# Moving the gate's integer rounding from VectorE and ScalarE to Pool, and taking the up maxima in one run, in an eight-core attention and feed-forward kernel

### Which function is being tuned?

```python
def act_qdq(x):
    qmax = 32767.0
    scale = jnp.maximum(jnp.max(jnp.abs(x)) / qmax, 1e-12)
    return jnp.clip(jnp.round(x / scale), -qmax - 1.0, qmax) * scale
def fixed_qdq_u16(x):
    return jnp.clip(jnp.round(x * 65536.0), 0.0, 65535.0) / 65536.0

x = act_qdq(layernorm(x))
up = act_qdq(x @ lpbq_dequant(w_up).T)
gate = act_qdq(x @ lpbq_dequant(w_gate).T)
sig = fixed_qdq_u16(jax.nn.sigmoid(gate))
gate = act_qdq(gate * sig)
o = act_qdq(gate * up)
return o @ lpbq_dequant(w_down).T
```

### What was edited?

Before, VectorE made the integers of gate chunk 0 and ScalarE those of chunks 1 and 2. After it, ScalarE makes those of chunk 0 and Pool those of chunks 1 and 2: Pool multiplies by the inverse scale and adds 1.5 * 2^23 in fp32, so that the low 16 bits of each word are the rounded integer, and ScalarE's sigmoid reads these halves with a stride of two. VectorE now takes the five up maxima that are left in one run and the up tensor's global maximum right behind, where they stood between the products before. The numbers of constant matmuls around them change from 24 and 13 to 6 and 24, with a wait for ScalarE's last copy of a gate tile between the two.

```diff
-            gq, gq_abs = early("gq", [P, FC0, T], i16), early("gq_abs", [P, FC0, T], i16)
+            gq, gq_abs = early("gq", [P, T], i16), early("gq_abs", [P, FC0, T], i16)
+            gq_wide = early("gq_wide", [P, FC0 - 1, T])
...
-        WARM = {"first loads": 18, "second layer norm": (4, 4), "token integers": 7, "up scale": 24,
-                "quantisation": {2: 13, 3: 22, 4: 6}, "attention layer norm": 9,
+        WARM = {"first loads": 18, "second layer norm": (4, 4), "token integers": 7, "up scale": 6,
+                "quantisation": {2: 24, 3: 22, 4: 6}, "attention layer norm": 9,
...
+            pool.wait_ge(raw_ready, NT)
+            pool.wait_ge(inv_ready, 1)
+            for c in range(1, FC0):
+                g.tensor_scalar(gq_wide[:, c - 1, :], g_raw[:, c, :], qs[:, 1, 1:2], MAGIC, ALU.mult, ALU.add
+                                ).then_inc(gq_pool, 1)
...
             keep_clock_up(7, WARM["up scale"])
+            pe.wait_ge(raw_ready, NT)
             for k in range(2, 5):
                 spread_max(k)
                 keep_clock_up(TILE_BANKS[NT - 1], WARM["quantisation"][k])
...
             def gate_integers(c):
-                af(gq[:, c, :], g_raw[:, c, :], ACT.Copy, scale=qs[:, 1, 1:2]).then_inc(gq_act, 1)
+
+                return gq[:, :] if c == 0 else gq_wide[:, c - 1, :].bitcast(i16).rearrange("p (t k) -> p t k", k=2)[:, :, 0]
...
             def gate_sigmoid(c):
-                act.wait_ge(gq_dve if c == 0 else gq_act, 1 if c == 0 else c)
+                act.wait_ge(gq_act if c == 0 else gq_pool, 1 if c == 0 else c)
                 if c == 0:
                     act.wait_ge(sg_ready, 1)
-                af(act3[:, c, :], gq[:, c, :], ACT.Sigmoid, scale=qs[:, 1, 2:3]).then_inc(sig_ready, 1)
+                af(act3[:, c, :], gate_integers(c), ACT.Sigmoid, scale=qs[:, 1, 2:3]).then_inc(sig_ready, 1)
             act.wait_ge(raw_ready, NT)
             act.wait_ge(inv_ready, 1)
-            gate_abs(0)
-            gate_sigmoid(0)
-            gate_integers(1)
-            gate_sigmoid(1)
-            gate_abs(1)
-            gate_integers(2)
-            gate_sigmoid(2)
-            gate_abs(2)
+            af(gq[:, :], g_raw[:, 0, :], ACT.Copy, scale=qs[:, 1, 1:2]).then_inc(gq_act, 1)
+            for c in range(FC0):
+                gate_sigmoid(c)
+                gate_abs(c)
...
-            dve.wait_ge(raw_ready, 2)
-            to_integers(gq[:, 0, :], g_raw[:, 0, :], 1).then_inc(gq_dve, 1)
             v.tensor_scalar(sg, qs[:, 1, 0:1], sx, None, ALU.mult).then_inc(sg_ready, 1)
...
-            raw_maximum(NT + 1)
-            raw_maximum(NT + 2)
+            for j in range(NT + 1, 2 * NT):
+                raw_maximum(j)
             dve.wait_ge(dve_done, n)
             guard(3, FC0, qs[:, 1, 3:4], SIG_STEPS)
-            product(0, sigmoid_steps(0))
-            raw_maximum(NT + 3)
-            raw_maximum(NT + 4)
-            n = sigmoid_steps(1)
-            raw_maximum(NT + 5)
             dve.wait_ge(raw_max, 2 * NT)
             join_max(2, NT)
-            product(1, n)
+            n = sigmoid_steps(0)
             global_max(2).then_inc(inv_ready, 1)
+            product(0, n)
+            product(1, sigmoid_steps(1))
             product(2, sigmoid_steps(2))
```

More of the change, by code:

```diff
@@ L149, in xattn_ffn_two_layers @@
         u_own_ready, sg_ready = sem("u_own_ready"), sem("sg_ready")
-        gq_dve, gq_act, gabs_ready, sig_ready, uq_ready, pq_dve, pq_act = (
-            sem("gq_dve"), sem("gq_act"), sem("gabs_ready"), sem("sig_ready"), sem("uq_ready"), sem("pq_dve"), sem("pq_act"))
+        gq_pool, gq_act, gabs_ready, sig_ready, uq_ready, pq_dve, pq_act = (
+            sem("gq_pool"), sem("gq_act"), sem("gabs_ready"), sem("sig_ready"), sem("uq_ready"), sem("pq_dve"), sem("pq_act"))
         p_ready, sgn_g_ready, sgn_ready, o_ready, down_ps = (sem("p_ready"), sem("sgn_g_ready"), sem("sgn_ready"),
```

### What did one profiled run look like?

One profiled execution on the slowest core, in us unless ns is written; L12 is line 12 of the kernel. 1 busy time (PEld: TensorE's weight loads), 2 busy tenths in 40 slices (PEclk: granted clock), 3 DMA queues, 4 the chain that ended last, 5 costly groups with the idle time before them and its releaser, 6 DMA issues.

```text
span 114.2 us, 1903 instructions; the slowest of 8 cores (111.7 to 114.2 us)
## 1 busy us (share of the span) xinstructions
PE 103.8 (91%) x692; PEld 88.6 (78%) x692; DVE 82.1 (72%) x231; ACT 66.6 (58%) x135; POOL 18.9 (17%) x34
## 2 busy tenths in 40 slices
PE   5947999979799999998889999999999988999991
PEld 5934678869588999897867667777778577999990
DVE  5869377898999999899716939976766764383432
ACT  5004379765986999995015259786462820765740
POOL 7042005920196000000034400000000001100000
PEclk9999599999999999999999999999999999999999
DMA  3999999999400000000000000000000000000000
GB/s 66 199 303 341 275 318 344 333 353 329 165 0 6 3 0 0 0 0 6 0 0 3 0 0 0 0 6 0 0 0 0 0 0 0 6 0 0 0 0 23
DMA packets 1704, 8.78 MB, mean 77 GB/s; under 512 B 192, under 2 KB 576, under 8 KB 1312
## 3 DMA queue, kind: packets, MB, share of 16 engines
q1 hardware_dynamic: 1552, 8.61, 24.4%
q10 hardware_dynamic: 144, 0.07, 0.2%
HBM read 8.61 MB, written 0.07 MB: 76 GB/s over the span
## 4 chain that ended last, share of the span: by engine, by line
PE 54%; DVE 21%; ACT 7%; DMA 6%; issue 5%; POOL 4%; SPq 1%; DVEq 0%; ACTq 0%
PE ps L582 7%; PE ps L590 6%; DMA ctxT<-ctxT_dram 6%; DVE max_cols L1072 4%; PE ps L305 4%; PE ps L521 3%; PE ps L522 3%; PE ps L523 3%; DVE act L1000 3%; PE ps L512 3%; PE ps L513 3%; PE ps L514 3%; POOL xs L268 2%; PE ps L436 2%; PE ps L533 2%
## 5 line engine op out<-in xcount | busy, mean ns | idle before, releaser
L305 PE MATMUL ps<-ones 128*128 128x128 f32 x244 | 30.5, 283 | 1.3 <-POOL minus_half L240 1.3
L305 PEld LDWEIGHTS ps<-ones 128*128 128x128 f32 x244 | 29.6, 200 | 1.4 <-POOL minus_half L240 1.3
L782 ACT ACTIVATE E<-ps 128x512 f32<-128x512 f32 x16 | 9.7, 605 | 7.3 <-PE ps L514 6.7
L1081 DVE TENSOR_TENSOR P_lo<-E,P_hi 128x512 fp32r<-128x512 f32 x16 | 10.9, 688 | 4.1 <-ACT P_hi L784 3.9
L249 POOL TENSOR_TENSOR rstd<-mv,minus_half 128x4 f32<-128x4 f32 (+1 forms) x4 | 3.2, 794 | 55.9 <-DVE mv L819 55.9
L796 ACT ACTIVATE hid<-ps,small 128x128 f32<-128x128 f32 x32 | 9.1, 370 | 4.4 <-PE ps L582 4.4
L1072 DVE TENSOR_REDUCE max_cols<-ps 128x1 fp32r<-128x1024 f32 x8 | 9.4, 1216 | 2.8 <-PE ps L478 2.8
L582 PE MATMUL ps<-x4T,w 128*128 128x128 f32 x64 | 8.6, 278 | 0.4 <-ACT x4T L792 0.4
L590 PE MATMUL ps<-w,hid 128*128 128x128 f32 x64 | 8.3, 275 | 0.0
L582 PEld LDWEIGHTS ps<-x4T,w 128*128 128x128 f32 x64 | 7.8, 192 | 0.6 <-ACT x4T L792 0.6
L976 DVE TENSOR_REDUCE amax<-ps 128x1 f32<-128x512 f32 x12 | 8.1, 687 | 0.0
(11 more groups left out here) (192 smaller groups left out, 209.2 us busy)
## 6 DMA issues: line engine op xcount, KB each, us to landing
w<-w_dram SPq DMA_DIRECT2D x2, 2048.0 KB, 22.5
watt<-watt_dram SPq DMA_DIRECT2D x1, 1792.0 KB, 13.1
wf<-wf_dram SPq DMA_DIRECT2D x1, 576.0 KB, 7.9
xs<-x_dram SPq DMA_DIRECT2D x2, 256.0 KB, 4.7
b<-b_dram SPq DMA_DIRECT2D x1, 512.0 KB, 25.6
ctxT<-ctxT_dram SPq DMA_DIRECT2D x1, 384.0 KB, 7.1
ctx<-ctx_dram SPq DMA_DIRECT2D x1, 384.0 KB, 14.2
small<-small_dram SPq DMA_DIRECT2D x1, 88.0 KB, 13.9
```

The lines of the kernel that those rows point to most:

```text
L305: mm(ps[:, bank, 0:P], ones[:, :], ones[:, :], start=True, stop=True)
L782: i = af(E[:, t, :], o, ACT.Exp, scale=SM_SCALE)
L1081: v.tensor_tensor(P_lo[:, t, :], E[:, t, :], P_hi[:, t, :].bitcast(fp32), ALU.subtract).then_inc(lo_dve, 1)
```

### How fast was the old version?

| | |
|---|---|
| time, 3 runs, median (lowest to highest) | 115.49 us (114.48 to 115.52) |
| span of the profiled execution, slowest core (all cores) | 114.2 us (111.7 to 114.2) |
| mean granted TensorE clock of that core | 0.985 (0.999 to 1.000 on the others) |
| busy share PE / DVE / ACT / POOL | 91% / 72% / 58% / 17% |
| chain that ended last | PE 54%, DVE 21%, ACT 7%, DMA 6%, issue 5%, POOL 4% |

### What did the forecast say?

VectorE was taken to bound the gate's quantisation; removing its 0.67 us integer pass and filling a short wait gains about 0.8 us, later stages unchanged: 115.49 - 0.8 = 114.7 us, range 113.9 to 115.8.

### What happened to the run time?

The edit saved 0.87% of the run time.

The kernel after takes 113.75 us (median of 11 runs, 113.03 to 114.17) against 114.94 us for the kernel before (11 runs beside it, 114.38 to 116.7). The ratio is 0.9913, with an interval of 0.9887 to 0.994: 0.7 to 1.3 us faster.

A forecast was written before the change was run, and what follows sets the result against it.

The forecast's parts named there:

- VectorE sets the pace, and the gain is about 0.8 us: Gate's quantisation: VectorE has no wait of note; losing its 0.67 us integer pass ends the third product near 46.1, not 46.94.
- TensorE has slack: Gate's quantisation: TensorE runs only clock-keeping matmuls there, 5.52 us of them in one row.
- ScalarE keeps up: Gate's sigmoids: the last starts near 41.85 and ends near 43.0 us; VectorE wants it near 44.1.
- The order as a small extra: VectorE's up maxima: putting all of them first also fills a short wait for the first sigmoid.
- Pool is needed: Gate integers, an experiment's theory: without Pool ScalarE comes last, stretch about 11.2 us; rival 10.0 us, no chance stated.
- The named way to be slower: Pool's passes and VectorE's sigmoid scaling hold each other up, or Pool exceeds 3 us a chunk: about 116.7 us; slower 0.11.
- The absolute time: Whole kernel: 115.49 - 0.8 = 114.7 us, range 113.9 to 115.8.

### Why was the prediction right, and where it was not?

**Main cause.** The kernel got faster because one VectorE pass of 0.67 us left a stretch that is bound by VectorE alone, while the new order kept VectorE from waiting for ScalarE, which now makes the integers of chunk 0 ahead of their sigmoid. From the reciprocal of the gate's scale to the join of the product maxima all eight cores take 10.00 us instead of 10.75. Every later stretch is unchanged to 0.1 us, and the ratio of 0.9913 (0.9887 to 0.994, 0.7 to 1.3 us) holds that 0.75.

**VectorE sets the pace, and the gain is about 0.8 us.** Right: 0.75 us, 0.67 of it the removed pass.

**TensorE has slack.** The conclusion held, the reading behind it did not. The prediction had TensorE run only constant matmuls in this stretch. In the traces before and after it still makes up tiles for the first 2.38 us after the reciprocal of the gate's scale (to 38.61 and 37.39 us), and VectorE's run of five maxima needs them. After the change the last tile is made 0.46 us before its maximum begins, a margin that the prediction did not weigh. The shifted counts of constant matmuls do not fill quite the same idle time either: TensorE now idles 0.57 us ahead of the join's transpose, where the trace before shows no wait.

**ScalarE keeps up.** Right. The forecast had the last sigmoid start 5.62 us after the reciprocal (41.85 against 36.23) and VectorE want it at about 7.9. The trace after has 5.61 and 7.90. Pool's passes were bounded at 1.1 to 2.4 us and took 1.1.

**The order as a small extra.** This step failed as an account of what each part is worth. The prediction counted the removed pass as a gain of its own and the new order as a short wait filled, worth about 0.1 us more. It priced the wait of the kernel before and left out the one that the moved integers make. The two are not a sum. With the order changed alone the stretch is 10.66 us (0.09 gained). With the integers moved alone it is 11.09 us, 0.34 lost, because VectorE reaches the first sigmoid's scaling early and waits 0.83 us, and then 0.34 us for the absolute values. Together they give 0.75. The whole of the gain hangs on VectorE having other work, three more maxima above all, where it would wait. The forecast sum came out because the change has both parts.

**Pool is needed.** Pool makes the integers of two of the three chunks. With ScalarE making all three chunks' integers the stretch is 11.45 us instead of 10.00: VectorE waits three times, 1.65 us in all, and the ratio to before is 1.0116 (1.0037 to 1.0195).

**The named way to be slower.** The prediction said that Pool and VectorE might hold each other up at the scaling of the sigmoid. The mechanism is real, but VectorE pays for it elsewhere, and it does not act in this kernel. With three more Pool passes laid over VectorE's work two products take 1.61 and 1.84 us instead of 1.23, and the stretch grows by 0.99 us; in the kernel after Pool ends 1.06 us before VectorE's first scaling. The Trainium skill, page "SBUF — State Buffer", section "Who interferes with whom", says that a VectorE instruction with two inputs in SBUF contends with a GpSimd instruction that reads SBUF, and that whoever issues first holds the shared ports for the whole instruction. The trace agrees on who contends: the products have two such inputs and lengthen, and the Pool pass that meets both of them and the scaling between them takes 2.62 us instead of 1.1. No run here shows by itself that the ports are held for a whole instruction.

**The absolute time.** 114.7 us was set off from a median of 115.49 us for the kernel before. In the later comparison that kernel has a median of 114.94, so 113.75 us is lower than the forecast, and 0.15 us below the range given. The level was mis-sized by 0.55 us, from three runs that spread over 1 us. The other 0.4 us is the step between the two medians, 1.19 us for a forecast 0.8; the interval of 0.7 to 1.3 us holds the forecast and the 0.75 of the stretch, and whether the rest is more than chance stays open.

### What carries over to other kernels?

Taking a pass off the engine that sets the pace was a gain here only because that engine had other work ready until its next input came (0.75 us gained with the new order, 0.34 lost without). In such a case look at which engine now makes that input and when, and lay independent work (here maxima that are due anyway) into the gap. Pool's help was free because Pool was done 1.06 us before VectorE's first scaling; run on over the products it cost 0.99 us, and this collision shows in the trace as longer instructions, not as waits. Where cores reach a stage at different times, compare the time between two fixed instructions: here it repeats to 0.02 us where whole times scatter by 1 us.

### What did the runs show of the hardware beyond that?

With ScalarE making all the integers TensorE stood idle for 2.03 us ahead of the same instruction on all eight cores of one execution. On core 0 and four others the granted clock stayed at 1.00 (2.4 GHz). On cores 1, 3 and 4 it fell to 0.50 (1.2 GHz) for a time after the idle. These are the stretches of core 0 and then of core 1 (columns: stretch, us, busy us of PE, PEld, DVE, ACT and POOL, clock, DMA share, GB/s):

```profile
44.00:46.00 2.00, 0.09 (x1) 0.09 (x1) 1.62 (x6) 2.00 (x4) 0.00 (x0) 1.00 0.00 0
46.00:48.00 2.00, 2.00 (x18) 2.00 (x19) 1.59 (x6) 2.00 (x5) 0.00 (x0) 1.00 0.00 0
```

```profile
46.00:48.00 2.00, 0.21 (x1) 0.21 (x2) 1.63 (x5) 2.00 (x5) 0.00 (x0) 1.00 0.00 0
48.00:50.00 2.00, 2.00 (x13) 2.00 (x13) 1.61 (x5) 2.00 (x5) 0.00 (x0) 0.65 0.00 0
50.00:52.00 2.00, 2.00 (x12) 2.00 (x11) 2.00 (x4) 2.00 (x3) 0.00 (x0) 0.50 0.00 0
```

The same idle time thus had two outcomes in one execution, and the fall cost 0.70 us on the cores that it hit. The kernel after leaves TensorE idle for 0.57 us at that place, and its clock stays at 1.00.
